# Attention output through DRAM, half by half, instead of through TensorE transposes

## The edit

`sums` is no longer transposed. As each half of 512 positions is copied out, SyncE stores it to a DRAM tensor `out_rows`. A period later it loads the 64 output rows of the unit into half of the partitions of `units`, which now holds a pair of units as 128 rows (heads and their elements) x 1024 positions, and the sums packed as 128 x 32. Another period later VectorE takes their reciprocals, SyncE stores these and loads them back spread over the 64 rows, and GpSimd multiplies a pair at a time. The last pair is finished at the start of `output`, which reads `units` as matmul weights directly, with no gather and no transposes. Beside this, loops of SyncE and GpSimd are unrolled.

```diff
+def pack_sums(sp, scratch, spread, units, unit, pair, parity, loaded):
+    heads = scratch[3][bass.ds(unit, 1), :, :, :]
+    values = heads[:, :, 0:HD, :].rearrange("a j d t -> (a j) d t")
+    sums = heads[:, :, HD:VW, :].rearrange("a j o (n w) -> (a j) (o n) w", w=PACKED)
+    sp.dma_start(spread[:, SEQ:SEQ + PACKED], sums).then_inc(loaded, 16)
+    sp.dma_start(pair_columns(units, pair, pair_rows(parity)), values).then_inc(loaded, 16)
+def invert_sums(nc, spread, ready):
+    nc.vector.reciprocal(spread[:, SEQ + PACKED:], spread[:, SEQ:SEQ + PACKED]).then_inc(ready, 1)
+def store_inverse(sp, scratch, spread, unit, stored):
+    rows = scratch[4][bass.ds(unit, 1), :, :].rearrange("a j (n w) -> (a j n) w", w=PACKED)
+    sp.dma_start(rows, spread[:, SEQ + PACKED:]).then_inc(stored, 16)
+def spread_inverse(sp, scratch, spread, unit, parity, loaded):
+    rows = scratch[4][bass.ds(unit, 1), :, :].rearrange("a j t -> (a j) t").unsqueeze(1).broadcast_to([GH, HD, SEQ])
+    sp.dma_start(spread[pair_rows(parity), 0:SEQ], rows).then_inc(loaded, 16)
+def scale_out(pool, spread, units, pair, scaled):
+    at = pair_columns(units, pair, slice(0, P))
+    pool.tensor_tensor(at, at, spread[:, 0:SEQ], ALU.mult).then_inc(scaled, 1)
...
@@ attend, order of the ring
-                if outputs and i == OUT_AT:
-                    out.append(("o", 0, -1))
@@ attend, SyncE
+            def store(v, h):
+                sp.wait_ge(out_copied, 2 * v + 1 + h)
+                at = slice(h * 512, (h + 1) * 512)
+                for j in range(GH):
+                    sp.dma_start(out_rows[v, j, :, at], sums[32 * j:32 * j + VW, at]).then_inc(out_stored[h], 16)
+            def pack(v):
+                for h in range(2):
+                    sp.wait_ge(out_stored[h], 64 * (v + 1))
+                sp.wait_ge(v_staged, 2 * (v // 2) + 2)
+                pack_sums(sp, scratch, spread, units, v, v // 2, v % 2, sums_loaded)
+            def finish(v):
+                sp.wait_ge(inverse_ready, v + 1)
+                store_inverse(sp, scratch, spread, v, inverse_stored)
+                sp.wait_ge(inverse_stored, 16 * (v + 1))
+                sp.sem_inc(inverse_free, 1)
+                if v % 2 == 0 and v >= 2:
+                    sp.wait_ge(scaled, v // 2)
+                spread_inverse(sp, scratch, spread, v, v % 2, inverse_spread)
...
+            for v in range(1, UNITS):
+                if v + 2 < UNITS:
+                    load(v + 2, (v + 2) % SETS)
+                store(v - 1, 1)
+                if v + 1 < UNITS:
+                    shift(v + 1, (v + 1) % SETS)
+                store(v, 0)
+                if v >= 2:
+                    finish(v - 2)
+                pack(v - 1)
@@ attend, GpSimd
+            def scale(pair):
+                pool.wait_ge(sums_loaded, 64 * (pair + 1))
+                pool.wait_ge(inverse_spread, 32 * (pair + 1))
+                pool.sem_inc(spread_passed, 1)
+                scale_out(pool, spread, units, pair, scaled)
...
+            for v in range(UNITS):
                 mask(v, v * NS)
                 if v + 2 < UNITS:
                     stage(v + 2, (v + 2) % SETS)
+                if v % 2 == 0 and v >= 4:
+                    scale(v // 2 - 2)
@@ attend, TensorE
-            def out_turn(v, banks):
-                pe.wait_ge(out_copied, 2 * v)
-                for qt in range(TPB):
-                    mm = nc.tensor.transpose(banks[:, qt // 4, qt % 4 * P:(qt % 4 + 1) * P], sums[:, qt * P:(qt + 1) * P], k.ident[:, :])
-                mm.then_inc(out_turned, 1)
@@ attend, ScalarE, copy_out
-                if h == 0 and not first(v):
-                    act.wait_ge(out_turned, v)
+                if not first(v):
+                    act.wait_ge(out_stored[h], 64 * v)
@@ attend, VectorE
-            def scale(v, banks):
...
-                nc.vector.reciprocal(by, rows[:, :, HD]).then_inc(recip_done, 1)
...
-                nc.vector.tensor_tensor(dst, rows[:, :, 0:HD], by.unsqueeze(2).broadcast_to([P, GH * TPB, HD]), ALU.mult).then_inc(out_scaled, 1)
+            def invert(v):
+                dve.wait_ge(sums_loaded, 32 * (v + 1))
+                dve.wait_ge(inverse_free, v + 1)
+                invert_sums(nc, spread, inverse_ready)
@@ output
+            for n, v in enumerate((UNITS - 2, UNITS - 1)):
+                if n == 1:
+                    pack_sums(sp, scratch, spread, units, v, v // 2, v % 2, sums_loaded)
+                sp.wait_ge(inverse_ready, n + 1)
+                store_inverse(sp, scratch, spread, v, inverse_stored)
+                sp.wait_ge(inverse_stored, 16 * (n + 1))
+                spread_inverse(sp, scratch, spread, v, v % 2, inverse_spread)
+            if gptq:
                 gptq["load"](sp)
...
+                scale_last()
                 for n in range(NT):
                     pool_tail_shift(k, pool, tail, n // TPC, n % TPC)
...
+            for n in range(NT):
+                b, tile = divmod(n, TPB)
+                if n == TPB:
+                    pe.wait_ge(last_scaled, 1)
+                tail_free(pe, tail, "normalized", n // TPC, n % TPC)
+                for kt in range(KT):
+                    turned = units[:, 2 * (b * KT + kt):2 * (b * KT + kt) + 2, :].rearrange("p a n -> p (a n)")
+                    mm = nc.tensor.matmul(tail["banks"][n % tail["depth"]][:, :], turned[:, tile * P:(tile + 1) * P], w["o"][:, kt, :],
+                                          start=(kt == 0), stop=(kt == KT - 1))
```

More of the change, by code:

```diff
@@ L464 @@
 HALF_DONE = [max(s for s, segs in enumerate(KEY_SLOTS) if any(a // 512 == h for _, a, _ in segs)) for h in range(2)]
-OUT_AT = 6
+INVERT_AT = 3
+PACKED = GH * SEQ // P
 COPY_AT = [2 * HALF_DONE[0] + 2 + VALUES_AFTER, 3]
@@ L476, in placed, with pair_columns, pair_rows, attend @@
     return out
-def attend(k, layer, kv_heads, scratch, units):
+def pair_columns(units, pair, rows):
+    return units[rows, bass.ds(2 * pair, 2), :].rearrange("p a n -> p (a n)")[:, 0:SEQ]
+def pair_rows(unit):
+    return slice(unit % 2 * HR, (unit % 2 + 1) * HR)
+def pack_sums(sp, scratch, spread, units, unit, pair, parity, loaded):
[15 more added lines that the diff above has]
+    pool.tensor_tensor(at, at, spread[:, 0:SEQ], ALU.mult).then_inc(scaled, 1)
+def attend(k, layer, kv_heads, scratch, units, spread):
     nc = k.nc
@@ L483, in attend @@
     KP = max(1, GV // 2)
-    q_parts, k_parts, shift_rows = scratch
+    q_parts, k_parts, shift_rows, out_rows, inverse_rows = scratch
     HP = HD * GH
@@ L497, in attend @@
         sums = sb("out_and_sums", [P, SEQ], F32)
-        recip = sb("recip", [P, TPB, GH], F32)
         stacks_loaded = [sem(f"stacks_loaded{i}") for i in range(SETS)]
@@ L505, in attend, with entries @@
         split_chain, max_ready, shift_stored = sem("split_chain"), sem("max_ready"), sem("shift_stored")
-        out_copied, out_turned, recip_done, out_scaled = sem("out_copied"), sem("out_turned"), sem("recip_done"), sem("out_scaled")
+        out_copied, out_stored, sums_loaded, inverse_ready = sem("out_copied"), [sem(f"out_stored{h}") for h in range(2)], sem("sums_loaded"), sem("inverse_ready")
+        inverse_stored, inverse_free, inverse_spread, spread_passed, scaled = sem("inverse_stored"), sem("inverse_free"), sem("inverse_spread"), sem("spread_passed"), sem("scaled")
         ring, out_bank = k.banks[0:RING], k.bank[6:8]
         LOADS = 4 * SLOTS * 16
-        def entries(v, outputs):
+        def entries(v):
             out = []
@@ L518, in entries @@
                     out.append(("q", (i + LEAD) % NQ, ahead - v))
-                if outputs and i == OUT_AT:
-                    out.append(("o", 0, -1))
             return out
         HEAD = [("q", i % NQ, i // NQ + 1) for i in range(NQ + LEAD)]
-        NORMAL, FIRST = entries(1, True), entries(0, False)
+        NORMAL = entries(0)
         def start_of(v):
-            return len(HEAD) if v == 0 else len(HEAD) + len(FIRST) + (v - 1) * len(NORMAL)
+            return len(HEAD) + v * len(NORMAL) if v < UNITS - 1 else start_of(UNITS - 2) + len(entries(UNITS - 2))
         block = ctx.enter_context(nc.Block())
@@ L566, in shift @@
                     sp.dma_start(q_stack[slot][at, :, :].bitcast(F32), by_pair[e, :, :, :]).then_inc(shift_loaded[slot], 16)
[L568 to L577, removed]
@@ L578, in _ @@
-            shift(UNITS - 2, (UNITS - 2) % SETS)
-            shift(UNITS - 1, (UNITS - 1) % SETS)
+            def store(v, h):
[8 more added lines that the diff above has]
+                pack_sums(sp, scratch, spread, units, v, v // 2, v % 2, sums_loaded)
@@ new lines, in finish @@
+            def finish(v):
[6 more added lines that the diff above has]
+                spread_inverse(sp, scratch, spread, v, v % 2, inverse_spread)
+            sp.sem_inc(inverse_free, 1)
+            for u in range(SETS):
+                load(u, u)
+                if u:
+                    shift(u - 1, u - 1)
@@ new lines, in _ @@
+            store(0, 0)
```

(112 more changed lines are left out.)

## What the kernel has to compute

```python
scores = einsum(q, k) / sqrt(16)
attn = softmax(where(causal, scores, -inf))
out = einsum(attn, v).transpose(0, 2, 1, 3).reshape(b, s, 512)
x = x + layernorm(out @ Wo)          # then x = x + layernorm(ffn(layernorm(x)))
```

## The kernel as it stood

| | |
|---|---|
| median of 3 runs | 2137.09 us |
| the profiled execution's own time, its span | 2133.0 us, 2131.1 us |
| busy share: TensorE, VectorE, ScalarE, GpSimd | 85%, 60%, 38%, 22% |
| mean granted clock of TensorE, share of full speed | 0.936 |
| one unit of attention, first layer (11 units in 337.4 us) | 30.7 us |
| one unit of attention, second layer (11 units in 336.1 us) | 30.6 us |

### Its profile

The page is one execution under the profiler, slowest core; times in us unless marked ns, Lnnn a source line. Parts: engine busy times, 40 slices in busy tenths (PEclk is TensorE's granted clock), DMA queues, the critical chain, the costliest instruction groups (busy, mean ns, idle before and its releaser), DMA issues. The chain is left out here.

```text
span 2131.1 us, 31454 instructions
## 1 busy us (share of the span) xinstructions
PE 1811.3 (85%) x9072; PEld 818.2 (38%) x9072; DVE 1275.6 (60%) x3614; ACT 816.3 (38%) x1022; POOL 459.4 (22%) x837
## 2 busy tenths in 40 slices
PE   6948888888889897999388788888885999999998
PEld 3523333333334454444133333333342444444443
DVE  5678988898844554555789887888369321011101
ACT  2105665565674343110056665666732211111000
POOL 3312222121221212333022122212255420000000
PEclk9968999999999898999589999999987999999999
DMA  8243322321300000223544434434052210000000
GB/s 289 112 90 48 48 40 33 47 47 25 46 3 0 1 0 30 98 89 119 61 61 63 58 38 61 62 43 52 2 156 77 72 35 20 0 20 0 20 0 20
DMA packets 57848, 111.15 MB, mean 52 GB/s; under 512 B 19687, under 2 KB 20727, under 8 KB 57224
## 3 DMA queue, kind: packets, MB, share of 16 engines
q1 hardware_dynamic: 54104, 98.81, 23.4%
q0 software_dynamic: 2048, 9.51, 1.5%
q10 hardware_dynamic: 1584, 1.57, 0.2%
HBM read 77.36 MB, written 32.51 MB: 52 GB/s over the span
## 5 line engine op out<-in xcount | busy, mean ns | idle before, releaser
L748 ACT ACTIVATE att_probs<-banks 128x1024 f32<-128x1024 f32 x576 | 573.5, 1025 | 448.2 <-PE banks L653 447.1
L793 DVE CUSTOM_DVE_ANT_0 banks<-banks,mask_q 128x128 f32<-128x128 f32 (+3 forms) x1024 | 468.6, 525 | 43.0 <-PE banks L642 34.2
L642 PE MATMUL banks<-att_k_stack,att_q_stack 48*128 48x512 f32 (+3 forms) x1536 | 291.9, 420 | 136.6 <-ACT att_probs L748 65.2
L600 POOL TENSOR_SCALAR_AFFINE_SELECT att_probs<-att_probs 128x256 f32<-128x256 f32 x512 | 199.8, 409 | 814.8 <-ACT att_probs L748 807.5
L790 DVE TENSOR_REDUCE att_chunk_max<-banks 128x2 f32<-128x1024 f32 x256 | 311.9, 1224 | 82.1 <-PE banks L642 60.1
L653 PE MATMUL banks<-att_q_stack,att_k_stack 50*128 50x512 f32 (+3 forms) x1536 | 292.9, 424 | 73.5 <-DVE att_chunk_max L793 54.1
L675 PE MATMUL banks<-att_probs,att_v_unit 128*17 128x512 f32 (+3 forms) x3072 | 316.6, 508 | 7.0 <-POOL att_probs L600 3.4
L1404 PE MATMUL banks<-ffn_xT,w_gate_up 128*128 128x512 f32 (+1 forms) x704 | 304.7, 595 | 0.7 <-ACT ffn_xT L225 0.7
L653 PEld LDWEIGHTS banks<-att_q_stack,att_k_stack 50*128 50x128 f32 x1536 | 134.3, 194 | 350.8 <-DVE att_chunk_max L793 174.9
L642 PEld LDWEIGHTS banks<-att_k_stack,att_q_stack 48*128 48x128 f32 x1536 | 149.4, 203 | 225.1 <-ACT att_probs L748 107.6
L1404 PEld LDWEIGHTS banks<-ffn_xT,w_gate_up 128*128 128x128 f32 (+1 forms) x704 | 132.6, 189 | 171.7 <-issue 170.7
(11 more groups left out here) (118 smaller groups left out, 1410.4 us busy)
## 6 DMA issues: line engine op xcount, KB each, us to landing
att_q_stack<-q_parts SPq DMA_DIRECT2D x192, 128.0 KB, 4.8
q_parts<-proj_parts SPq DMA_DIRECT2D x32, 512.0 KB, 2.8
att_k_stack<-k_parts SPq DMA_DIRECT2D x96, 128.0 KB, 6.8
k_parts<-proj_parts SPq DMA_DIRECT2D x20, 512.0 KB, 2.7
att_k_stack<-k_parts SPq DMA_DIRECT2D x96, 64.0 KB, 4.4
gate_up_room<-in_qweight_gu SPq DMA_DIRECT2D x8, 688.0 KB
x<-in_x SPq DMA_DIRECT2D x4, 1024.0 KB, 12.1
out<-x SPq DMA_DIRECT2D x16, 256.0 KB, 2.0
```

Source lines behind the costliest of these rows:

```text
L600: pool.affine_select(out=block, in_=block, compare_op=ALU.is_ge, fill=0.0, base=0, pattern=[[0, 2], [1, P]], channel_multiplier=-1).then_i ...
L642: mm = nc.tensor.matmul(banks[:, e, at:at + b - a], q_stack[slot][rows, p, qt * P:(qt + 1) * P], k_stack[slot][rows, p % KP, a:b], start=T ...
L748: nc.scalar.activation(probs[(c * NS + s) % PROB_SETS][p][:, :, :], ring[(begin + pos) % RING][:, :, :], ACT.Exp, scale=1 / HD ** 0.5).the ...
L793: r = nc.vector.tensor_tensor_reduce(out=banks[:, e, at:at + b - a], in0=banks[:, e, at:at + b - a], in1=k.mask_q[:, 512 - b + a:], scale= ...
```

## Timing with the edit

Run time went up by 20.5%.

The changed kernel takes 2576.51 us (median of 4 runs, 2563.45 to 2582.14) against 2136.77 us before: a ratio of 1.2046, 95% interval 1.1993 to 1.2100. It is 440 us slower.

The account below looks back on a forecast made before the run. The prediction took a coupled pipeline of TensorE and VectorE, sharing a ring of three PSUM pairs, to bound the kernel where the change acts. It summed 2137 - 42 + 10 - 7 + 8 = 2106 us, range 2080 to 2138.

Parts of the forecast that it names:

- it was mostly waiting, so I charge nothing: SyncE's queue in attention: 12 more issues a unit were taken to cost 0 us.
- strongest rival: SyncE's in-order queue makes loads or shift rows 2 us late a unit, about 2155 us in all; chance of slower 0.13.
- The gain of 1.3 us a unit, 42 us in all: Attention loop: dropping the output's transposes and scaling saves 1.3 us a unit, 42 us for 32 units.
- VectorE's saving of 0.7 us: Attention, per unit: VectorE loses 0.35 + 0.69 us of work and gains a 0.35 us reciprocal, net some 0.7 us.
- a TensorE saving of up to 2.0: Attention, per unit: 1.12 us of transposes and 0.85 us idle until VectorE's scaling freed the slot, up to 2.0 us.
- two coupled engines: Attention loop: TensorE and VectorE, each busy about 84%, coupled because key and query scores share three PSUM pairs.
- The charge of 10 us for GpSimd's multiply beside VectorE: Attention: GpSimd's 128x1024 multiply, once a pair, may hold VectorE; 10 us charged for 14 of them.
- gain 7 us in the first layer and lose 8 in the second: Output stages: first layer gains about 7 us net, second loses about 8.
- the reasons that the prediction gave: Output stages: 9.6 us of transposes go each; first bound by TensorE, second by VectorE unpacking weights whose load queues behind the chain.
- a ring: Attention loop: three PSUM pairs shared by key and query scores; the output turn was a 37th entry.

## Review

### Why the prediction was wrong

The forecast was 2106 us, 31 us faster, with a range of 2080 to 2138 us; the kernel took 2576.51 us, 440 us more than before.

**The main cause.** The output's way through DRAM was made of transfers that use few of the 16 DMA engines: stores of 17 rows on one engine (share 0.06, 21 GB/s), loads and spread of 64 rows from an outer size of 4 on four (share 0.25, 55 GB/s). With the stores widened to 32 rows a head, and the loads and the spread split into transfers of 16 rows, and nothing else altered, the kernel took 2135.92 us instead of 2576.51, 0.9998 times the time before. So these shapes cost the 440 us. Alone, the split loads and spread brought 2264.24 us and the wide stores, with 1.9 times the bytes, 2423.46 us.

**How it reached the end of the kernel.** SyncE waits in its order until the reciprocals' own store (the inverse's store) has landed, 6.9 us behind the narrow stores of the halves, and VectorE's reciprocal of a later unit could start only 13.7 us after the last issue of the loads. It stands ahead of the row maxima in VectorE's order, so the maxima, SyncE's store and load of them (the shift rows), the output's stores and its loads formed a loop of 45.5 us a unit where a unit had taken 29.2 at full clock. Moving the reciprocal behind the maxima gave 2386.78 us: VectorE's wait went from 403.5 to 87.9 us, but TensorE then waited for its stacks of queries and keys, whose loads are queued behind the same transfers (197.2 us, 40.5 in the kernel before). The loop was one way of the lateness, not its source. The reciprocal also waited for more than it needs, since the sums and the 256 KB of rows count up one semaphore; what a semaphore for the sums alone would bring was not tried.

The Trainium skill, "DMA: Bandwidth & Descriptors", section "Two DMAs through the same engine are not ordered", says that a dependent transfer must wait for the completion of the first. The path has two such waits in a unit on SyncE. The one for the inverse's store cost 6.7 us each time, and 1.1 us with wide transfers; the one for the halves' stores stands behind it and shows no cost in the loop. What happens without these waits no run here shows.

**The step that failed: "it was mostly waiting, so I charge nothing".** This was said of the SyncE queue and its 12 more issues a unit. The prediction counted issues, and there it was right: with six issues a unit more than the change has, and wide transfers, the kernel still came back to the time before. It didn't ask how long each transfer takes to land, nor what waits for that. The price was 401 us in attention, 12.5 us a unit on average and 16.3 in the unit that took 45.5. The prediction did name this way as its strongest rival, with loads or shift rows 2 us late in each unit and 2155 us in all; the direction was right and the size too small by a factor of about six.

**The gain of 1.3 us a unit, 42 us in all, was mis-sized too.** It lay between VectorE's saving of 0.7 us and a TensorE saving of up to 2.0, on two coupled engines. With the output path left out of attention, a unit at full clock fell from 29.2 to 28.8 us, so 0.4 us, about 13 us for 32 units; TensorE and VectorE were busy 1.4 and 0.9 us less, and idle for most of that instead. All of attention took only 4.8 us less than before (934.1 against 938.9), so the forecast's 42 us were not there to be had.

**The charge of 10 us for GpSimd's multiply beside VectorE** was of the right order. The multiply takes 2.36 us each, in every second unit. With wide transfers, the four units of the first layer's loop that had a multiply and full clock took 29.15 to 29.20 us, with VectorE busy 25.8 to 25.9; two later than the third unit and without it took 28.70 and 28.76 us, with VectorE busy 25.4. With the path left out and a shorter fill in the multiply's place such units did not differ (28.77 to 28.84 us either way). So the multiply, or what else falls into every second unit, costs some 0.45 us there; for 14 of them that is an estimate of 6 us. It takes back the 0.4 us that such a unit had gained.

**The output stages** were forecast to gain 7 us in the first layer and lose 8 in the second. With the change they lost 19.9 and 27.2: the last pair's chain there has the same narrow transfers. With wide ones they gained 4.4 us (80.9 to 76.5) and lost 4.8 (592.3 to 597.1), so the signs and about the sizes came out once the transfers were wide; the reasons that the prediction gave were not tested one by one.

**The clock** took part. TensorE's granted clock was 0.50 in the stall and for the first 12 us of work after it, and from the reciprocal to the end of the row maxima 17.3 us passed; at full clock, with wide transfers, the same stretch took 13.6 us (292.03 to 305.65). So up to 3.7 of the 16 us that a unit of 45.5 us had grown by are the slower clock after the wait and not the wait itself.

### What to carry to other kernels

Before output goes through DRAM, write down for each transfer its outermost size on both sides, and read in a trace how many DMA engines it occupies; a size of 17, or of 4, may cost more than the bytes do. Splitting two transfers a unit, each of 64 rows, into four of 16 rows was worth 312 us here. Then follow the queue's order: every wait for a landing holds back what is issued after it, and a consumer placed ahead of unrelated work turns lateness into a loop. A saving on engines that share a ring is measured at full clock, unit by unit, before it is multiplied by the number of units.

### What the runs showed of the hardware that was not expected

- One DMA engine carried the stores of 17 rows of 2 KB at 21 GB/s, and four carried rows of 4 KB at 55 GB/s, while 16 engines moved 136 GB/s of mixed loads: 21, 14 and 8.5 GB/s an engine. The transfers differ in shape and direction too, so these rates don't show what the number of engines does by itself.
- A narrow transfer delays others: after a 16 KB store of 128 rows, issued behind four stores on one engine, SyncE could go on only 6.9 us after the issue (401.71 to 408.57); behind stores on 16 engines it was 1.6 us (311.65 to 313.27).
- TensorE stood still from about 413 to 425 us. Its granted clock was 1.00 up to 414, 0.74 in the next 2 us and 0.50 from 416 us, and it came back only in the stretch from 436 to 440 us. The kernel before shows the same on a smaller scale: apart from the first unit of each layer, six ran at 0.85 to 0.90 and took 32.9 to 35.1 us in place of 29.2. In the one at 305.83 us TensorE was busy only 2.03 us of the 4 from 316 us on, while a unit's loads kept the DMA share at 0.98; its clock was 1.00 then, 0.69 in the next 4 us and 0.50 in the 4 after. Why TensorE ran short of work there is open.
